# Attention scores with the bias carried by a channel of x, and GpSimd's first weight subtractions cut in pieces

**Trace summary.** One profiled execution on the slowest core, in us unless ns is written; L12 is line 12 of the kernel. 1 busy time (PEld: TensorE's weight loads), 2 busy tenths in 40 slices (PEclk: granted clock), 3 DMA queues, 4 the chain that ended last, 5 costly groups with the idle time before them and its releaser, 6 DMA issues.

```text
span 248.7 us, 4600 instructions
## 1 busy us (share of the span) xinstructions
PE 216.8 (87%) x1255; PEld 182.0 (73%) x1255; DVE 134.4 (54%) x432; ACT 107.8 (43%) x216; POOL 135.3 (54%) x119
## 2 busy tenths in 40 slices
PE   0889799979996748889999999999999999999830
PEld 0643678868875747678888888888888888888720
DVE  0289416796567593154375455556555656555530
ACT  2034243636664200552863757645849444433300
POOL 3000000780780786995399399898798996221130
PEclk9999858999999595999999999999999999999996
DMA  4999001157167000247507404719301102111000
GB/s 93 374 394 371 5 3 42 42 185 261 43 221 268 0 3 22 63 154 270 170 24 283 160 26 152 288 23 372 84 3 47 41 7 82 22 45 43 5 25 15
DMA packets 11824, 29.41 MB, mean 118 GB/s; under 512 B 2222, under 2 KB 8241, under 8 KB 10770
## 3 DMA queue, kind: packets, MB, share of 16 engines
q1 hardware_dynamic: 6848, 21.70, 24.5%
q0 software_dynamic: 2064, 5.12, 6.9%
q10 hardware_dynamic: 2882, 2.24, 2.7%
HBM read 24.85 MB, written 4.72 MB: 119 GB/s over the span
## 4 chain that ended last, share of the span: by engine, by line
PE 72%; POOL 9%; DVE 5%; DMA 5%; issue 3%; ACT 3%; ACTq 0%; SPq 0%; POOLq 0%; DVEq 0%
PE ps L860 26%; PE ps L872 10%; PE ps L839 5%; PE ps L875 4%; PE ps L725 4%; PE ps L745 3%; PE ps L684 3%; PE ps L766 3%; PE ps L727 3%; POOL wgu L377 3%; DMA xin<-x_rows,table 2%; PE ps L714 2%; DMA wqT<-in_WqT 2%; DVE xn L921 2%; PE ps L705 2%
## 5 line engine op out<-in xcount | busy, mean ns | idle before, releaser
L860 PE MATMUL ps<-wgu,xhT 128*128 x360 | 81.4, 379 | 1.2 <-DVE xhT L1078 1.2
L377 POOL TENSOR_TENSOR wgu<-raw_gu,wgu (+1 forms) x16 | 51.3, 3234 | 51.2 <-ACT wgu L535 51.1
L860 PEld LDWEIGHTS ps<-wgu,xhT 128*128 128x128 f32 x360 | 65.1, 188 | 11.9 <-issue 1.4
L872 PE MATMUL ps<-wd,hT 128*128 x120 | 42.8, 394 | 2.1 <-DVE hT L1087 2.1
L445 POOL DMA_INDIRECT xin<-x_rows,table x23 | 22.6, 982 | 25.4 <-DVE xin L1108 20.2
L1095 DVE TENSOR_TENSOR A<-xin,ps 128x512 f32<-128x512 f32 (+1 forms) x40 | 20.5, 520 | 25.2 <-ACT xin L615 15.2
L450 POOL DMA_INDIRECT out<-xin,table x20 | 20.3, 1015 | 19.7 <-DVE xin L1108 14.5
L615 ACT ACTIVATE xin<-ps 128x512 f32<-128x512 f32 (+1 forms) x40 | 18.5, 465 | 28.5 <-PE ps L860 28.4
L875 PE MATMUL ps<-wd,hT 128*128 x100 | 28.0, 280 | 0.0
L381 POOL TENSOR_TENSOR wd<-both,wd (+1 forms) x8 | 28.0, 3494 | 0.0
L872 PEld LDWEIGHTS ps<-wd,hT 128*128 128x128 f32 x120 | 22.5, 187 | 6.6 <-issue 2.5
(11 more groups left out here) (153 smaller groups left out, 316.2 us busy)
## 6 DMA issues: line engine op xcount, KB each, us to landing
raw_gu<-in_Wgu SPq DMA_DIRECT2D x8, 1408.0 KB, 6.5
both<-in_Wd SPq DMA_DIRECT2D x8, 640.0 KB, 4.2
xin<-in_x SPq DMA_DIRECT2D x8, 256.0 KB, 7.9
x_rows<-x ACTq DMA_DIRECT2D x8, 256.0 KB, 2.5
both<-in_WdL SPq DMA_DIRECT2D x16, 64.0 KB, 4.7
both<-in_ctxT SPq DMA_DIRECT2D x1, 960.0 KB, 8.1
xin<-x_rows,table POOLq DMA_INDIRECT x23, 3.2
out<-xin,table POOLq DMA_INDIRECT x20, 2.5
```

The source lines that it names most:

```text
L377: ins = pool.tensor_tensor(lo, src, hi, ALU.subtract)
L860: last = pe.matmul(ps[:, g, 0:2 * WIDE if g < 2 else 4 * REST], xhT[:, j % 2, x_part, c, :], w, start=(c == 0 and (x_part, w_part) == (0, 0)),
L872: last = pe.matmul(ps[:, 6, 0:2 * H], hT[:, 0, c, :], wd[:, slot, c].rearrange("p o a n -> p (o a n)"), start=(c == 0), stop=(c == CI - 1) ...
```

**Timings so far.**

| what | value |
|---|---|
| time, median of 3 runs | 253.21 us (250.12 to 255.03) |
| the profiled execution's own time | 250.75 us |
| its span | 248.7 us |
| TensorE busy | 216.8 us (87%) |
| VectorE busy | 134.4 us (54%) |
| GpSimd busy | 135.3 us (54%) |
| ScalarE busy | 107.8 us (43%) |
| chain that ended last: the brow matmuls of the batches, L727 | 2.6% of the span |
| the same: the matmuls that make A, L684 | 2.7% |
| the same: the experts' gate and up matmuls, L860 | 26.2% |

**Reference program.**

```python
xn = layernorm(x)                              # no gain, no bias: its 256 channels sum to 0
Q = xn @ Wq + bq; K = ctx @ Wk + bk; V = ctx @ Wv + bv
attn = softmax(Q @ K.T) * 256 ** -0.5
x = x + tanh(g_xattn) * (attn @ V)
h = layernorm(x)
e = argmax(h @ router_w.T)                     # one expert per token
x = x + tanh(g_ffn) * (silu(h @ gate_w[e].T) * (h @ up_w[e].T)) @ down_w[e].T
```

**Change tried.** The 256 channels of a normalised token sum to zero, so its last channel is minus the sum of the others. The changed kernel subtracts the last column of the weight product from the other columns, sets the last channel of xn to one (once, in both of its now two buffers), and puts the bias column in the last column of MT. The row `brow`, its eight matmuls, its two evictions and the closing matmul of each score tile are gone. ScalarE evicts each half of MT as its matmuls end, with the subtraction as the bias of the eviction, and VectorE makes the corresponding difference of Wq, `wqx`, for the small vector `wqbk`. On VectorE the second batch is normalised right after the first; the scales of the last six batches are computed after the first batch's minima, by a shorter chain (`newton_fused`). GpSimd subtracts the first two experts' weights in eight plus three operations each instead of two plus one.

```diff
-        xn = sb("xn", [P, TB, H])
+        xn = sb("xn", [P, 2, TB, H])
...
+        def newton_fused(eng, chain, mean, rs, nm, n):
+            ve, y, a = nwt[:, 0, 0:n], nwt[:, 1, 0:n], nwt[:, 2, 0:n]
+            for step in range(3):
+                chain(eng.tensor_tensor(a, y, y, ALU.mult))
+                chain(eng.scalar_tensor_tensor(out=a, in0=a, scalar=-0.5, in1=ve, op0=ALU.mult, op1=ALU.mult))
+                chain(eng.scalar_tensor_tensor(out=rs if step == 2 else y, in0=a, scalar=1.5, in1=y, op0=ALU.add, op1=ALU.mult))
+            return eng.scalar_tensor_tensor(out=nm, in0=mean, scalar=-1.0, in1=rs, op0=ALU.mult, op1=ALU.mult)
...
-                lambda: pool.memset(ones_row[:], 1.0),
+                lambda: pool.memset(xn[:, :, :, H - 1:H], 1.0),
...
-            for e in range(SPLIT - 1):
-                low_first(e)
+            def low_pieces(e):
+                pool.wait_ge(a_hg, e + 1)
+                for c in range(C):
+                    for g in range(4):
+                        n = slice(HALF * g, HALF * (g + 1))
+                        src = raw_gu[:, e % RAW, GU // C * c + HALF * g:GU // C * c + HALF * (g + 1)]
+                        ins = pool.tensor_tensor(wgu[:, e, 1, c, n], src, wgu[:, e, 0, c, n].bitcast(F32), ALU.subtract)
+                ins.then_inc(p_lg, 1)
+                pool.wait_ge(a_hd, e + 1)
+                for c in range(0, CI, 2):
+                    ins = pool.tensor_tensor(wd[:, e, c:c + 2, 1, :], raw_d[:, 1, c:c + 2, :],
+                                             wd[:, e, c:c + 2, 0, :].bitcast(F32), ALU.subtract)
+                ins.then_inc(p_ld, 1)
...
+            for e in range(SPLIT - 1):
+                low_pieces(e)
...
-            act.wait_ge(t_mt, 1)
             for m in range(C):
-                act.activation(MT[:, m, :], ps[:, 4 + m, 0:H + 1], ACT.Copy).then_inc(a_mt, 1)
-            act.activation(wqbk[:, 0:C], ps[:, 4, 300:300 + C], ACT.Copy, scale=-1.0).then_inc(a_mt, 1)
-            act.activation(wqbk[0:1, C:C + 1], ps[0:1, 5, 300:301], ACT.Copy, scale=-1.0).then_inc(a_mt, 1)
+                act.wait_ge(t_mt, m + 1)
+                act.activation(negc[:, m:m + 1], ps[:, 4 + m, H - 1:H], ACT.Copy, scale=-1.0).then_inc(a_neg, 1)
+                act.activation(MT[:, m, H - 1:H], ps[:, 4 + m, H:H + 1], ACT.Copy)
+                act.wait_ge(a_neg, m + 1)
+                act.activation(MT[:, m, 0:H - 1], ps[:, 4 + m, 0:H - 1], ACT.Identity,
+                               bias=negc[:, m:m + 1]).then_inc(a_mt, 1)
+            act.wait_ge(t_wqbk, 1)
+            act.activation(wqbk[:], ps[:, 6, 0:C], ACT.Copy, scale=-1.0).then_inc(a_wqbk, 1)
...
-            for n in range(2):
-                act.wait_ge(t_br, n + 1)
-                act.activation(brow[0:1, 480 * n:480 * n + 480], ps[0:1, 6 + n, 0:480], ACT.Identity, scale=-1.0,
-                               bias=wqbk[0:1, C:C + 1]).then_inc(a_br, 1)
...
-            for n in range(2):
-                for c in range(C):
-                    last = pe.matmul(ps[0:1, 6 + n, 0:480], MT[:, c, H:H + 1], ctx_sb[:, c, 480 * n:480 * n + 480],
-                                     start=(c == 0), stop=(c == C - 1))
-                last.then_inc(t_br, 1)
...
-                    last = pe.matmul(ps[:, bank, K * k:K * k + K], ones_row[:], brow[0:1, K * i:K * i + K],
-                                     start=False, stop=True)
...
-                    ins = dve.tensor_scalar(xn[:, k, :], xin[:, t, :], rs1[:, t:t + 1], nm1[:, t:t + 1],
+                    ins = dve.tensor_scalar(xn[:, i % 2, k, 0:H - 1], xin[:, t, 0:H - 1], rs1[:, t:t + 1], nm1[:, t:t + 1],
                                             ALU.mult, ALU.add)
...
+            dve.wait_ge(d_wq, 32)
+            dve.tensor_tensor(wqx[:, :, 0:H - 1], wqT[:, :, 0:H - 1], wqT[:, :, H - 1:H].to_broadcast([P, C, H - 1]),
+                              ALU.subtract).then_inc(v_wqx, 1)
+            dve.tensor_copy(wqx[:, :, H - 1:H], wqT[:, :, H:H + 1]).then_inc(v_wqx, 1)
...
                 if lo == 0:
+                    scales(t)
                     norm1(0)
+                    norm1(1)
...
-            norm1(1)
             context(0)
             minima(0)
+            scales(slice(2 * TB, NTOK))
             norm1(2)
```

More of the change, by code:

```diff
@@ L91, in flamingo_moe @@
         ident = sb("ident", [P, P])
-        ones_row = sb("ones_row", [1, P])
         tri = sb("tri", [P, P], BF16)
@@ L100, in flamingo_moe @@
         starts = sb("starts", [P, NT, 1])
-        MT = sb("MT", [P, C, H + 1])
-        wqbk = sb("wqbk", [P, C + 1])
+        MT = sb("MT", [P, C, H])
+        negc = sb("negc", [P, C])
+        wqbk = sb("wqbk", [P, C])
         A = sb("A", [P, C, B * K])
-        brow = sb("brow", [P, B * K])
         V = sb("V", [P, B, H])
@@ L124, in flamingo_moe @@
         x1T = wkT[:, :, 0:H]
+        wqx = xnT
         pick = sb("pick", [P, NTOK])
@@ L195, in flamingo_moe @@
         a_tg = sem("a_tg")
-        t_mt, a_mt = sem("t_mt"), sem("a_mt")
+        t_mt, a_neg, a_mt, a_wqbk = sem("t_mt"), sem("a_neg"), sem("a_mt"), sem("a_wqbk")
         t_v, v_v = sem("t_v"), sem("v_v")
         t_a, a_a = sem("t_a"), sem("a_a")
-        t_br, a_br = sem("t_br"), sem("a_br")
+        v_wqx, t_wqbk = sem("v_wqx"), sem("t_wqbk")
         v_chain = sem("v_chain")
@@ L544, in high_d @@
                      wd[:, slot, :, 0, :].rearrange("p o c n -> p (o c) n")).then_inc(a_hd, 1)
-            act.wait_ge(a_mt, C + 2)
+            act.wait_ge(a_wqbk, 1)
             for q in range(4):
@@ L667, in _ @@
                 for c in range(C):
-                    pe.matmul(ps[:, 4 + m, 0:H + 1], wkT[:, c, P * m:P * m + P], wqT[:, c, :],
-                              start=(c == 0), stop=(c == C - 1))
+                    last = pe.matmul(ps[:, 4 + m, 0:H + 1], wkT[:, c, P * m:P * m + P], wqT[:, c, :],
+                                     start=(c == 0), stop=(c == C - 1))
+                last.then_inc(t_mt, 1)
+            pe.wait_ge(v_wqx, 2)
             for m in range(C):
                 for c in range(C):
-                    pe.matmul(ps[:, 4, 300 + m:301 + m], wqT[:, c, P * m:P * m + P], wkT[:, c, H:H + 1],
-                              start=(c == 0), stop=(c == C - 1))
-            for c in range(C):
-                last = pe.matmul(ps[0:1, 5, 300:301], wqT[:, c, H:H + 1], wkT[:, c, H:H + 1],
-                                 start=(c == 0), stop=(c == C - 1))
-            last.then_inc(t_mt, 1)
+                    last = pe.matmul(ps[:, 6, m:m + 1], wqx[:, c, P * m:P * m + P], wkT[:, c, H:H + 1],
+                                     start=(c == 0), stop=(c == C - 1))
+            last.then_inc(t_wqbk, 1)
             pe.wait_ge(d_ctx, 16)
-            pe.wait_ge(a_mt, C + 2)
+            pe.wait_ge(a_mt, C)
             for q in range(4):
@@ L705, in turn1 @@
                         last = pe.transpose(ps[:, 0, S * c + P * k:S * c + P * k + P],
-                                            xn[:, k, P * c:P * c + P], ident[:])
+                                            xn[:, i % 2, k, P * c:P * c + P], ident[:])
                 last.then_inc(t_t1, 1)
@@ L724, in scores @@
                     for c in range(C):
-                        pe.matmul(ps[:, bank, K * k:K * k + K], xnT[:, c, P * k:P * k + P],
-                                  A[:, c, K * i:K * i + K], start=(c == 0), stop=False)
-                    last = pe.matmul(ps[:, bank, K * k:K * k + K], ones_row[:], brow[0:1, K * i:K * i + K],
-                                     start=False, stop=True)
+                        last = pe.matmul(ps[:, bank, K * k:K * k + K], xnT[:, c, P * k:P * k + P],
+                                         A[:, c, K * i:K * i + K], start=(c == 0), stop=(c == C - 1))
                 last.then_inc(t_s, 1)
@@ L772, in _ @@
             turn1(0)
-            pe.wait_ge(a_br, 2)
             pe.wait_ge(d_wv, 16)
@@ L914, in norm1, with scales @@
             def norm1(i):
-                dve.wait_ge(v_st1, 1 if i < 2 else 2)
-                if i:
-                    dve.wait_ge(t_t1, i)
+                if i < 2:
+                    dve.wait_ge(v_st1, 1)
+                else:
+                    dve.wait_ge(v_st1, 2)
+                    dve.wait_ge(t_t1, i - 1)
                 for k in range(TB):
                     t = TB * i + k
-                    ins = dve.tensor_scalar(xn[:, k, :], xin[:, t, :], rs1[:, t:t + 1], nm1[:, t:t + 1],
+                    ins = dve.tensor_scalar(xn[:, i % 2, k, 0:H - 1], xin[:, t, 0:H - 1], rs1[:, t:t + 1], nm1[:, t:t + 1],
                                             ALU.mult, ALU.add)
                 ins.then_inc(v_xn, 1)
+            def scales(t):
+                n = t.stop - t.start
+                link(guess(dve, link, mv1[:, t, 1], n))
+                newton_fused(dve, link, mv1[:, t, 0], rs1[:, t], nm1[:, t], n).then_inc(v_st1, 1)
+            dve.wait_ge(d_wq, 32)
```

(7 more changed lines are left out.)

**Predicted.** The prediction took TensorE's chain through attention as the bound, with time removed there moving the end one for one: 2.7 + 6.0 + 1.0 + 1.0 = 10.7 us, 253.2 - 10.7 = 242.5 us, range 238.5 to 247.5.

**After the run.** New time over old: 0.938, so faster.

The changed kernel takes 235.32 us (median of 10 runs, 233.04 to 238.13), the kernel before 251.64 us (10 runs, 249.28 to 255.03): the medians are 16.3 us apart. The ratio, 0.938 with a 95% interval of 0.933 to 0.943, is taken from the runs near each kernel's fastest and makes it about 15.6 us. The predicted 242.5 us and its range of 238.5 to 247.5 us were too slow. The profiled executions differ by 15.6 us: spans of 248.7 and 233.1 us.

A forecast was written before the change was run, and what follows sets the result against it.

The forecast's parts named there:

- two closing matmuls per batch: In attention: removing two matmuls with brow per batch, 0.41 us each over eight batches, 6.6 us, taken as 6.0.
- the stretch at half clock: Granted clock averaged 0.77 over 23.8 to 46.2 us in the kernel before; one such dip was assumed again.
- The feared way to end slower: Earlier, gappier start keeps TensorE at its lower clock six more batches: 16 us more, about 258.7 us; slower given 0.03.
- The pieces: Fifth batch: GpSimd's subtractions in quarter-length pieces shorten VectorE's normalisations, returning 1 us of TensorE's 1.33 us standing.
- the bias row's matmuls: Before attention: removing them saves 3.31 us, less about 0.6 for A's last eviction now bare, so 2.7 us.
- an earlier making of A: Start: MT evicted from its own half of the product, so A can begin about 1 us earlier than 13.30 us.
- The sum: Whole kernel: 2.7 + 6.0 + 1.0 + 1.0 = 10.7 us saved.
- starting time: Time of the kernel before from which the forecast subtracted its gains: 253.2 us.
- The foreseen wait for the deferred scales: Scales now ahead of the third normalisation may make TensorE wait where it had the bias row; no size given.

**Why the prediction was wrong in its size, though the direction held.**

- **Main cause, shown.** The gain is above all the removal of the 16 one-row matmuls that closed the score tiles, two per batch: the changed kernel with them put back took 248.1 us instead of 235.3 (244.4 to 248.9 in four runs), so they are some 10 to 13 of the 16 us. The prediction gave them 6.0. That price holds with GpSimd's subtractions cut in pieces; with whole subtractions the same removal brought 5.2 us (247.4 to 242.2).
- **The step that failed: two closing matmuls per batch at 0.41 us each, 6.6 us, cut to 6.0 for slack.** It took the matmuls' own line for their cost. The matmuls next to them were slower too, and a steady batch fell from 5.79 to 4.64 us, by 1.15 instead of 0.82: 9.2 us in eight batches at that rate, 8.8 in the trace, where the last one gained 0.74. No slack was missing: TensorE ran without a gap through batches of 4.64 us. With the closing matmul kept but 128 rows deep instead of one, a batch took 5.09 us, 0.22 us per matmul against 0.58. What in the one-row shape costs this was not taken apart.
- **The step that assumed the stretch at half clock would come again failed too.** Before, the second batch ran at half clock (0.50 from 29.1 to 37.6 us) and took 8.33 us. After, that batch takes 4.22 us at 1.00: 4.1 us less, of which 1.15 is the matmuls', so about 3 us is the clock's. TensorE waited 1.37 us for the first probabilities in both, as in every kernel run (1.38 in one). The clock then stayed at 0.50 for some 8 us in the three profiled kernels that had one-row matmuls in the first two batches, and at 1.00 through the same batch in the four that had none there: no closing matmuls with whole subtractions or with pieces, deep ones, or one-row ones only from the third batch on. The eighth, without closing matmuls but with the bias row's one-column matmuls put back ahead of the first batch, had a shorter fall, 0.50 from 29 to 31 us. That is one profiled execution of each, and no sure rule: one of 16 later runs of the kernel before had a mean clock of 0.969 and took 246.7 us, against 0.923 to 0.955 and 250.1 us or more in the others. Which of its falls that run was without isn't on record. The feared way to end slower, six more batches at half clock, did not come either. The Trainium skill's page TensorE: Matmul & The Clock Gate, Part 1: The HAM clock gate, has the same two levels, 1.2 and 2.4 GHz.
- **The pieces: 1.0 us predicted, from the 1.33 us that TensorE stood.** In the kernel before, GpSimd's long subtractions held VectorE's normalisation in one batch, which took 7.36 us instead of 5.79; that 1.57 us is gone. Put back whole in the changed kernel, the subtractions cost 6.9 us (242.2 against 235.3): VectorE's normalisation was held for 5.88 us, TensorE ran dry and then ran at half clock, so one batch took 11.3 us. With the one-row matmuls also in place the whole subtractions cost one batch 1.5 us in the trace, and no difference between the whole times was resolved (247.4 against 248.1 us). The prediction read the pieces' worth off the slow batches, where part of the hold was hidden, and added its terms as if each were worth the same without the others.
- **The start: 2.7 us predicted for the bias row's matmuls and 1.0 for an earlier making of A, 2.4 measured.** The bias-row matmuls left and A began 1.0 us earlier, as forecast, but the matmuls that make A took 8.20 us instead of 6.68, with the clock at 1.00 in both: the first weight loads took 0.34 us instead of the later 0.19. Other executions of nearly the same start took 6.68 to 8.85 us, so this term varies by itself; what sets it stays open.
- **The sum.** In the two profiled executions attention ends 16.8 us earlier: 2.4 from the start, 8.8 from the closing matmuls, 3.3 from the clock in the second and third batch, 1.6 from VectorE's normalisation no longer held, and 0.7 at attention's end, where the clock fell to 0.50 before and not after. The prediction counted 3.7, 6.0, nothing, 1.0 and nothing. Its starting time was also high: 253.2 us was the median of three runs, and ten have 251.6.
- **What held.** The time came out of TensorE's chain in attention, and the sort moved with it. The foreseen wait for the deferred scales is there and small, 0.68 us ahead of the third batch's transposes.
- **What was not foreseen.** The last tile's down matmuls ran at the lower clock and took 3.81 us instead of 2.24, so about 1.6 us came back there.

**What to carry to other kernels.**

Price a small TensorE operation by the period of the loop with and without it, not by its own line: here a one-row matmul of 120 columns cost 0.58 us in place, a 128-row one 0.22. A wait that hides in a slow loop is worth more once the loop is faster, so price parts of a change against the loop as it will be: GpSimd's whole operations cost about 1.5 us, in one batch, beside batches of 5.80 us, and 6.9 us beside batches of 4.64. Read the granted clock of each stretch, and ask what TensorE did ahead of a fall before assuming that it stays: here the stretch at 0.50 in the second batch, worth about 3 us, left with the small matmuls.

**What the runs showed of the hardware that was not expected.**

- A deep matmul with the same columns was cheaper than a shallow one between deep ones: two closing matmuls of 128 rows made a batch 5.09 us, two of one row 5.80 us (both with zeros as the moving side), so a bias row would cost less as 128 rows, by this measurement.
- One hold of 5.88 us on VectorE cost 6.9 us in all, since TensorE was nearly idle for 4 us, its clock fell to 0.50, and the work that followed ran at half pace.
- The time of the same eight matmuls that make A (x16 in the rows) varied from 6.68 to 8.85 us between kernels that are alike up to there.
